# The folds of the rotary cross projection as three fp16 products instead of fp32 ones

**Profiler page.** The page is one execution under the profiler, slowest core; times in us unless marked ns, Lnnn a source line. Parts: engine busy times, 40 slices in busy tenths (PEclk is TensorE's granted clock), DMA queues, the critical chain, the costliest instruction groups (busy, mean ns, idle before and its releaser), DMA issues. The chain is left out here.

```text
span 740.7 us, 15816 instructions
## 1 busy us (share of the span) xinstructions
PE 675.4 (91%) x5517; PEld 453.4 (61%) x5517; DVE 583.6 (79%) x1142; ACT 421.8 (57%) x1324; POOL 384.9 (52%) x340
## 2 busy tenths in 40 slices
PE   8998999997576799999997999799999999999987
PEld 4674676796244454444444776477777777776754
DVE  4568889766888766676767898988888898889787
ACT  2668787555677322322357885355656566665675
POOL 1502855291355153344685553556666778767312
PEclk9999999999989699999999999999999999999999
DMA  8564000300000324410000000023422212121001
GB/s 240 146 201 180 1 2 2 97 7 0 1 2 0 90 86 114 165 37 1 25 19 1 2 2 1 22 65 101 140 85 59 64 46 66 45 65 24 1 8 51
DMA packets 33606, 41.96 MB, mean 57 GB/s; under 512 B 15104, under 2 KB 23296, under 8 KB 32640
## 3 DMA queue, kind: packets, MB, share of 16 engines
q1 hardware_dynamic: 32304, 39.95, 18.1%
q10 hardware_dynamic: 1232, 1.11, 0.5%
HBM read 40.00 MB, written 1.05 MB: 55 GB/s over the span
## 5 line engine op out<-in xcount | busy, mean ns | idle before, releaser
L2469 POOL TENSOR_TENSOR ra_direct<-ra_direct,ra_crossed 128x512 f32<-128x512 f32 x64 | 81.1, 1268 | 71.3 <-DVE ra_crossed L2655 71.0
L2655 DVE SCALAR_TENSOR_TENSOR ra_crossed<-bank,ra_bias,ra_sin 64x512 f32<-64x512 f32 x128 | 96.0, 750 | 1.9
L1871 POOL TENSOR_TENSOR r_turned<-r_times_a,r_times_b 128x1024 f32<-128x1024 f32 x24 | 56.4, 2348 | 65.6 <-DVE r_times_b L2093 65.6
L852 POOL TENSOR_TENSOR c_probs<-c_probs,c_inverse 128x512 f32<-128x512 f32 x32 | 33.2, 1039 | 58.3 <-DVE c_inverse L879 58.3
L2604 ACT ACTIVATE ra_probs_t<-bank 64x256 f32<-64x256 f32 x64 | 24.2, 378 | 63.5 <-PE bank L2543 63.1
L2612 ACT ACTIVATE ra_probs<-ra_masked,ra_neg_max 128x64 f32<-128x64 f32 x128 | 42.9, 336 | 17.8 <-DVE ra_neg_max L2675 17.5
L2179 POOL TENSOR_TENSOR ra_w_lo<-ra_raw,ra_w_hi 128x768 f16<-128x768 f32 x32 | 52.7, 1646 | 0.0
L816 ACT ACTIVATE c_probs<-bank,c_neg_max 128x128 f32<-128x128 f32 x128 | 45.6, 384 | 11.5 <-DVE c_neg_max L870 11.4
L58 PE MATMUL bank<-xt_hi,ra_w_hi 128*128 128x512 f16 x128 | 49.3, 385 | 0.9 <-PEq L1815 0.9
L58 PE MATMUL bank<-xt_hi,ra_w_lo 128*128 128x512 f16 x128 | 49.0, 383 | 0.0
L58 PE MATMUL bank<-xt_lo,ra_w_hi 128*128 128x512 f16 x128 | 49.0, 383 | 0.0
(11 more groups left out here) (313 smaller groups left out, 2204.3 us busy)
## 6 DMA issues: line engine op xcount, KB each, us to landing
ra_raw<-l_attn_w_dram SPq DMA_DIRECT2D x32, 384.0 KB, 3.0
wq<-l_wq_dram SPq DMA_DIRECT2D x16, 256.0 KB, 3.5
wo<-l_wo_dram SPq DMA_DIRECT2D x16, 256.0 KB, 3.9
wkcq<-l_wkcq_dram SPq DMA_DIRECT2D x16, 192.0 KB, 3.1
ra_wo<-l_attn_wo_dram SPq DMA_DIRECT2D x1, 2048.0 KB, 10.6
wqr<-l_wqr_dram SPq DMA_DIRECT2D x16, 96.0 KB, 3.1
x_res<-x_dram ACTq DMA_DIRECT2D x4, 256.0 KB, 4.6
wkv<-l_wkv_dram SPq DMA_DIRECT2D x16, 64.0 KB, 2.8
```

What stands on the lines that cost most here:

```text
L852: nc.gpsimd.tensor_tensor(out=probs[u][:, at, :], in0=probs[u][:, at, :], in1=inverse[u][:, at].unsqueeze(2).broadcast_to([P, HP, L]), op= ...
L1871: nc.gpsimd.tensor_tensor(out=turned[k % 3][:], in0=times_a[k % 2][:], in1=times_b[k % 2][:], op=ALU.add).then_inc(rotated, 1)
L2469: nc.gpsimd.tensor_tensor(out=direct[e][k][:], in0=direct[e][k][:], in1=crossed[k][:], op=ALU.add).then_inc(roped, 1)
L2655: ins = nc.vector.scalar_tensor_tensor(dst[out_lo:out_lo + rows].rearrange("p t (b s) -> p (t b) s", b=2), src[lo:lo + rows], bias[e][lo:l ...
```

**Starting point.**

| what | value |
|---|---|
| median of 3 runs | 740.38 us |
| the profiled execution's own time | 742.42 us |
| its span | 740.7 us |
| TensorE matmul busy | 675.4 us (91%) |
| VectorE busy | 583.6 us (79%) |
| ScalarE busy | 421.8 us (57%) |
| GpSimd busy | 384.9 us (52%) |
| mean granted TensorE clock | 0.976 |
| busy from 308 to 328 us: TensorE, VectorE, ScalarE, GpSimd | 19.85, 12.06, 5.36, 9.33 us |
| busy from 368 to 388 us: the same | 18.67, 13.47, 9.04, 18.91 us |

**Computes.**

```python
q_hk = (hidden_q @ Wq.T).reshape(Bv, Sv, H, K)
q_big = jnp.einsum('bshk,hkq->bshq', q_hk, w_kc_q)
q_big = _apply_rope(q_big, sin_q[None, :, None, :], cos_q[None, :, None, :])
q_r = jnp.einsum('bshq,hqr->bhsr', q_big, W_qr)
k_r = jnp.einsum('bld,hdr->bhlr', kv_r, W_kr)
scores = jnp.einsum('bhsr,bhlr->bhsl', q_r, k_r)
attn = jax.nn.softmax(scores, axis=-1)
```

**Patch.** The fold weights and `turned` are split into fp16 high and low parts. ScalarE writes `turned_hi`; GpSimd writes the first half of `turned_lo` and VectorE the second half. A fold is then three fp16 products per fp32 one. It is issued behind the second big product of step k instead of ahead of it. `turned` has two buffers instead of three, and the fp32 fold weights one instead of two. ScalarE's and VectorE's new steps, and VectorE's splits of the latent banks, are placed as the diff shows. The first probabilities of the attention use the room of a big weight instead of a tile of their own.

```diff
--- before.py
+++ after.py
@@ -1820,15 +1820,20 @@
         big_hi = [m.big_hi0, sb("big_hi1", [P, CC, 2, NCH * P], F16)]
         big_lo = [m.big_lo0, sb("big_lo1", [P, CC, 2, NCH * P], F16)]
 
-        fold_outer = [m.fold_outer0, sb("fold_outer1", [P, 2, 2, P])]
-        fold_inner = [m.fold_inner0, sb("fold_inner1", [P, 2, DC])]
+        fold_outer, fold_inner = m.fold_outer0, m.fold_inner0
+        outer_hi, outer_lo = ([sb(f"outer_{n}{v}", [P, 2, 2, P], F16) for v in range(2)] for n in ("hi", "lo"))
+        inner_hi, inner_lo = ([sb(f"inner_{n}{v}", [P, 2, DC], F16) for v in range(2)] for n in ("hi", "lo"))
 
         times_a = [sb(f"times_a{r}", [P, 2, TH * P]) for r in range(2)]
         times_b = [sb(f"times_b{r}", [P, 2, TH * P]) for r in range(2)]
-        turned = [sb(f"turned{r}", [P, 2, TH * P]) for r in range(3)]
+        turned = [sb(f"turned{r}", [P, 2, TH * P]) for r in range(2)]
+        turned_hi, turned_lo = ([sb(f"turned_{n}{r}", [P, 2, TH * P], F16) for r in range(2)] for n in ("hi", "lo"))
         table_a, table_b = sb("table_a", [P, NCH, 2, S]), sb("table_b", [P, NCH, 2, S])
 
-        tables, cleared = g.sem("r1_tables"), g.sem("r1_cleared")
+        tables = g.sem("r1_tables")
+        split_high, split_low = g.sem("r1_split_high"), g.sem("r1_split_low")
+        turned_high = g.sem("r1_turned_high")
+        pool_turned_low, dve_turned_low = g.sem("r1_pool_turned_low"), g.sem("r1_dve_turned_low")
         g_done, g_hi, g_lo = g.sem("r1_g_done"), g.sem("r1_g_hi"), g.sem("r1_g_lo")
         a_done, a_kept = g.sem("r1_a_done"), g.sem("r1_a_kept")
         o_done, o_high, o_kept = g.sem("r1_o_done"), g.sem("r1_o_high"), g.sem("r1_o_kept")
@@ -1850,7 +1855,8 @@
             return [flat[:, v * PAIRS * P:(v + 1) * PAIRS * P].rearrange("p (n b s) -> p n b s", n=PAIRS, b=2)
                     for v in range(2)]
 
-        room = {"probs": [sb("probs0", [P, PAIRS, L])[:], wide(times_a[0])],
+        first_probs = m.big0[:].rearrange("p v c w n -> p (v c w n)").bitcast(F32)[:, 0:PAIRS * L]
+        room = {"probs": [first_probs.rearrange("p (n l) -> p n l", n=PAIRS), wide(times_a[0])],
                 "probs_t": [wide(times_b[0]), wide(times_a[1])],
                 "ctx_hi": contexts(times_b[1]), "ctx_lo": contexts(turned[0])}
         ln = g.ln1
@@ -1864,12 +1870,14 @@
         @block.gpsimd
         def _(pool):
             ln.rstd(pool, 2)
-            nc.gpsimd.memset(fold_outer[1][:], 0.0).then_inc(cleared, 1)
             for k in range(STEPS):
                 pool.wait_ge(multiplied, 2 * k + 2)
-                wait(pool, folded, k - 2)
-                nc.gpsimd.tensor_tensor(out=turned[k % 3][:], in0=times_a[k % 2][:], in1=times_b[k % 2][:],
+                wait(pool, dve_turned_low, k - 1)
+                nc.gpsimd.tensor_tensor(out=turned[k % 2][:], in0=times_a[k % 2][:], in1=times_b[k % 2][:],
                                         op=ALU.add).then_inc(rotated, 1)
+                pool.wait_ge(turned_high, k + 1)
+                nc.gpsimd.tensor_tensor(out=turned_lo[k % 2][:, 0, :], in0=turned[k % 2][:, 0, :],
+                                        in1=turned_hi[k % 2][:, 0, :], op=ALU.subtract).then_inc(pool_turned_low, 1)
                 at = k - (STEPS - PER_QUAD)
                 if 0 <= at < 2:
                     split_rotary_low(nc, g, pool, at, at)
@@ -1959,23 +1967,28 @@
                 if k < 2:
                     pe.wait_ge(ln.ready, 3 + k)
                 if unit % 2 == 0 and k % NCH == 0:
-                    wait(pe, a_kept, unit // 2)
-                pe.wait_ge(rotated, k + 1)
+                    pe.wait_ge(split_low, 2 * (unit // 2 + 1))
+                pe.wait_ge(pool_turned_low, k + 1)
+                pe.wait_ge(dve_turned_low, k + 1)
+                hi, lo = turned_hi[k % 2], turned_lo[k % 2]
                 if c == 1:
+                    parts = split_factors(inner_hi[v], inner_lo[v], hi, lo)
                     for w in range(2):
-                        for e in range(2):
-                            rows, cols = slice(e * HD, (e + 1) * HD), slice((1 - e) * HD, (2 - e) * HD)
-                            mm = nc.tensor.matmul(latent_bank[e][cols, :], fold_inner[v][rows, w, :],
-                                                  turned[k % 3][rows, w, :], start=False, stop=(w == 1),
-                                                  skip_group_check=True)
+                        for j, (inner, moving) in enumerate(parts):
+                            for e in range(2):
+                                rows, cols = slice(e * HD, (e + 1) * HD), slice((1 - e) * HD, (2 - e) * HD)
+                                mm = nc.tensor.matmul(latent_bank[e][cols, :], inner[rows, w, :],
+                                                      moving[rows, w, :], start=False,
+                                                      stop=(w == 1 and j == len(parts) - 1), skip_group_check=True)
                     mm.then_inc(folded, 1)
                 else:
                     e = c // 2
                     wait(pe, q_lo, 4 * unit - 2 + 2 * e)
+                    factors = []
                     for w in range(2):
-                        mm = nc.tensor.matmul(latent_bank[e][:], fold_outer[v][:, w, e, :], turned[k % 3][:, w, :],
-                                              start=(w == 0), stop=(w == 1))
-                    mm.then_inc(folded, 1)
+                        factors += split_factors(outer_hi[v][:, w, e, :], outer_lo[v][:, w, e, :],
+                                                 hi[:, w, :], lo[:, w, :])
+                    accumulate(nc, latent_bank[e][:], factors).then_inc(folded, 1)
 
             for k in range(STEPS):
                 quad, place = k // PER_QUAD, k % PER_QUAD
@@ -1985,9 +1998,9 @@
                     ln.transpose(pe, 2)
                 if k == 1:
                     ln.transpose(pe, 3)
+                big(k, 1)
                 if k >= 2:
                     fold(k - 2)
-                big(k, 1)
                 if quad + 1 < QUADS:
                     if place in (0, 2):
                         multiply_g(quad + 1, place // 2)
@@ -2016,15 +2029,24 @@
 
             def keep_a(quad):
                 act.wait_ge(a_done, quad)
-                wait(act, folded, PER_QUAD * (quad - 1))
-                if quad == 1:
-                    act.wait_ge(cleared, 1)
-                v = quad % 2
-                nc.scalar.activation(fold_inner[v][:], a_bank[:, :, 1, :], ACT.Copy)
+                act.wait_ge(split_low, 2 * quad)
+                nc.scalar.activation(fold_inner[:], a_bank[:, :, 1, :], ACT.Copy)
                 for c, p0, rows, side in KEPT:
-                    e = nc.scalar.activation(fold_outer[v][p0:p0 + rows, :, c // 2, side * DC:(side + 1) * DC],
+                    e = nc.scalar.activation(fold_outer[p0:p0 + rows, :, c // 2, side * DC:(side + 1) * DC],
                                              a_bank[p0:p0 + rows, :, c, :], ACT.Copy)
                 e.then_inc(a_kept, 1)
+
+            def split_fold(quad):
+                v = quad % 2
+                wait(act, a_kept, quad)
+                wait(act, folded, PER_QUAD * (quad - 1))
+                nc.scalar.activation(outer_hi[v][:], fold_outer[:], ACT.Copy).then_inc(split_high, 1)
+                nc.scalar.activation(inner_hi[v][:], fold_inner[:], ACT.Copy).then_inc(split_high, 1)
+
+            def turn_high(k):
+                act.wait_ge(rotated, k + 1)
+                wait(act, folded, k - 1)
+                nc.scalar.activation(turned_hi[k % 2][:], turned[k % 2][:], ACT.Copy).then_inc(turned_high, 1)
 
             def keep_o(quad):
                 act.wait_ge(o_done, quad + 1)
@@ -2040,10 +2062,14 @@
 
             keep_o(0)
             ln.high(act, 2)
+            act.wait_ge(g.r1_first_kept, 1)
+            split_fold(0)
             for k in range(STEPS):
                 quad, place = k // PER_QUAD, k % PER_QUAD
                 if k == 1:
                     ln.high(act, 3)
+                if k:
+                    turn_high(k - 1)
                 if place % NCH == 1 and k >= NCH:
                     for side in range(2):
                         high(k // NCH - 1, side)
@@ -2052,6 +2078,8 @@
                         keep_g(quad + 1, place // 2)
                     if place == 3:
                         keep_a(quad + 1)
+                    if place == 4:
+                        split_fold(quad + 1)
                     if place == 5:
                         keep_o(quad + 1)
                 at = k - (STEPS - PER_QUAD)
@@ -2059,6 +2087,7 @@
                     split_rotary_high(nc, g, act, at, at, 1)
                 elif at >= 2:
                     split_output_high(nc, g, act, at - 2)
+            turn_high(STEPS - 1)
             for q in range(2):
                 att.exponentials(act, 0, q)
             for side in range(2):
@@ -2103,6 +2132,18 @@
```

(29 more changed lines are left out.)

**Predicted.** Steps 0 to 17 were taken as bound by TensorE, the last quad as paced by GpSimd. The terms -6.5 + 9.6 + 1.6 + 1.5 gave about +6 us: 746 us, range 738 to 753.

**Outcome.** The edit cost 2.8% of the run time.

| | before | after |
|---|---|---|
| median of 3 runs | 740.38 us | 762.03 us (759.56 to 764.04) |
| ratio to before | | 1.028 (95%: 1.0249 to 1.0311) |
| span of the profiled execution | 740.7 us | 760.4 us |

A forecast was written before the change was run, and what follows sets the result against it.

The forecast's parts named there:

- The direction: Whole kernel: slower, about +6 us; chance of slower by over 0.5% 0.60, within 0.5% 0.26, faster 0.14.
- the mechanism in the last quad: Last quad, adds 18 to 23: GpSimd already sets the pace, so its longer step with weight splits lengthens the quad.
- TensorE's saving: Outer folds, steps 0 to 17: fp16 saves some 0.6 us each with gaps, about 11 us over 18 folds.
- 6.5 us saved in the first three quads: First three quads: net saving counted after the longer chain of engines and VectorE's late rotation, -6.5 us.
- a GpSimd step of 4.75 us: GpSimd per step: add 2.35, wait for ScalarE 1.04, half subtract about 1.1 us; 4.75 us with the waits.
- TensorE's 5 us: TensorE per step: the time it would need with the weight products after the change, 5 us.
- VectorE's lateness: VectorE: query splits wait on a fold behind the second big product, so its next rotation comes late; no separate size.
- The last quad: Add 18 to add 23: five steps at 4.75 us plus 9.65 us of splits, 33.4 us, 9.6 us more.
- Behind add 23: After the last add: 2.2 us of high and low part against 0.6 us saved on the fold, +1.6 us.
- the softmax: Behind add 23: first softmax queues behind the high and low parts on ScalarE and VectorE, about 1.5 us more.
- The way to the other side: TensorE keeps 11 us, the two-step distance absorbs part of GpSimd's last quad, the softmax hides: about 735 us.
- The rival: Experiments' theory B: fold and VectorE order causes the loss; old order would give 745 to 752 us; no chance stated.

**Why the prediction was wrong.**

**The direction held, and the mechanism in the last quad; in the first three quads both failed.** The forecast was 746 us, 6 us slower, in a range of 738 to 753; the kernel took 762.03 us, 21.65 us slower (ratio 1.028). The main cause of the outcome is that splitting the turned tokens hangs a serial chain on GpSimd: add, wait for ScalarE's high part, subtract half a tile, and in the last quad a weight split. There a step with a weight split of 128x1024 went from about 4.4 us (adds at 369.00 and 373.39 us) to 7.21 us. From the start of GpSimd's add 18 to that of add 23 (the 24 adds counted from 0) it took 35.1 us instead of 23.8. With GpSimd's subtract left out the kernel took 745.73 us, 16.3 us less; with VectorE's half left out 752.71 us, 9.3 us less; with the whole split left out and the same six fp16 products per fold 733.68 us. So the fp16 folds gain 8.1 us, and the split with its hand-offs costs 28.4 us. The kernel before took 740.38 us beside the kernel after and 741.8 to 741.9 us beside these runs, so these differences hold to some 1.5 us.

**TensorE's saving.** About 11 us over 18 folds (0.6 us each) were expected if nothing else binds. With the split left out the first three quads took about 91.6 us from the first add to add 18 in place of 98.6: 7.0 us, 0.39 us per fold. The term was sized too high: from start to start an fp16 fold measures 1.39 us, not 1.29, against 1.72 us before.

**The step that failed: 6.5 us saved in the first three quads.** They lost 2.8 us instead (98.6 to 101.4), 9.3 us off, the largest miss. The forecast held one average against another, a GpSimd step of 4.75 us just under TensorE's 5 us, and so let TensorE set the pace. The traces show two things in its place.

First, a step at the forecast size saves nothing. The terms of the step were right for GpSimd alone, 2.35 + 1.17 + 1.15 us. With VectorE's half left out its adds did follow each other at 4.64 us in most steps, and yet the three quads took 98.6 us, as before the change: all of the 6.5 us were gone. One step of each quad took 8.55 us (345.24 to 353.79 us): ScalarE's high part came 0.8 us later than usual, and the next add waited 2.62 us for VectorE's rotation. In the kernel after, too, VectorE came late once per quad, behind its splits of the latent banks and of the fold weights, and GpSimd stood idle (2.62 us before the add at 324.93 and again before that at 358.40 us). The prediction had named VectorE's lateness, but gave it no price of its own. Without the split of the turned tokens it came too (5.25 us idle before 350.83 us), and the next add followed after 2.3 us and made it good; with the chain on GpSimd the next add came only 5.53 us later (358.40 to 363.93), so that the time was lost. This is read from the traces; no run changed the lateness alone.

Second, GpSimd's step was not of that size. VectorE's half runs at the same moment, released by the same high part, and then GpSimd's subtract takes 1.66 us (starts at 374.14 and 374.18 us), or the next add 2.73. The steps in which GpSimd waited for ScalarE alone took 4.6 to 5.5 us (5.14 from 275.40 to 280.54 us), and the five of a quad 25.6 us together. With the one late step a quad took 33.47 us (adds 6 and 12 at 297.00 and 330.47 us), no less than the 33.5 us that lay between the first outer folds of two quads before the change (264.7 and 298.2 us). Leaving VectorE's half out gave back the remaining 2.8 of the 9.3 us.

How the 9.8 us between the 91.6 without the split and the 101.4 divide between waiting, VectorE's own time and the stretching isn't settled; left out one at a time, GpSimd's half gives back 4.6 us of it and VectorE's 2.8.

**The last quad.** 9.6 us more were expected, 11.3 measured. The mechanism held: GpSimd's serial step sets the pace there. The stretched subtract was missing, 0.5 us in each of five steps; a part of it was covered because the step was counted a little too long, as the run without VectorE's half shows, whose last quad took 32.6 us where 33.4 had been forecast.

**Behind add 23.** 1.6 us for the high and low part less a shorter fold, and 1.5 us for the softmax, were expected; the way from add 23 to the next stage's rotation grew by 2.8 us (82.0 to 84.8). The sum held, its terms did not, so that part is luck. The last fold began 2.8 us later behind add 23 than before (5.21 us after its start instead of 2.40) and wasn't shorter but longer, 2.70 us instead of 1.86, in a stretch with a granted clock of 0.50 (398 to 408 us). So it ended 3.6 us later, not 1.6, and later work made up for a part of that. How much the clock costs in the whole isn't shown: without GpSimd's half the last fold ran at full clock (granted clock 1.00 from 380 to 390 us), and the way was 84.8 us too.

**What was in no term.** The first add already began 1.9 us later in the profiled run (260.60 to 262.53). In the other six kernels, which all have the new preamble, that start lies between 258.4 and 262.2 us, around the 260.60 of before, so no run shows it to be an effect of the change. With 2.8 + 11.3 + 2.8 it makes the 18.9 us by which the next stage's first rotation starts late (465.0 to 483.9), out of 19.7 us between the profiled spans. The other 2 us of the 21.65 are the profiled execution before, which took 742.42 us where the median is 740.38.

**The way to the other side**, 735 us, asked for a last quad that absorbs GpSimd's work in the two steps between rotation and fold. It can't: the end of the quad is GpSimd's own last add, whatever lead the others have. 733.68 us came only with the split gone. The rival that the new order (fold behind the second big product, VectorE's splits later) costs the time is refuted: with the old order of both and the splits kept the kernel took 775.72 us, 13.7 us more.

**What to carry to other kernels.**

Count a split into high and low parts as a chain of hand-offs, not as three small loads: the engine that adds, waits and subtracts pays the other engine's time too, and in a stretch where it already sets the pace (here GpSimd, 18.91 us busy of 20) all of it goes to the end. Don't hold the average step of one engine against that of another: a chain without slack can't make good a step that comes late once, and here a GpSimd step of 4.64 us against a forecast need of 5 us on TensorE saved nothing. Where the split goes matters as much as its size: moving GpSimd's half a step later removed its wait for ScalarE and made the kernel 7.6 us slower, because the fold's lead of two steps was used up. Before believing a gain on the busiest engine, run the cheaper operation with its preparation left out; here that would have shown an upper bound of 8.1 us against a preparation that costs 28.4 us.

**What the runs showed of the hardware.**

VectorE and GpSimd hold each other up when VectorE's operation reads two SBUF tensors. Before the change, VectorE's rotations read a PSUM bank and an SBUF table beside the adds, and all 24 adds lasted 2338 to 2358 ns. With the low part all on VectorE the adds had a median of 3261 ns and its 128x1024 subtract, `turned` less `turned_hi`, lasted 1207 to 3366 ns. One such pair, in the run without GpSimd's half:

```profile
368.06 0.68 DVE L2142 TENSOR_TENSOR r_turned_lo<-r_turned,r_turned_hi 128x512 f16<-128x512 f32 x1
...
368.23 2.75 POOL L1876 TENSOR_TENSOR r_turned<-r_times_a,r_times_b 128x1024 f32<-128x1024 f32 x1 [1.54 <-DVE r_times_b L2119]
```

The subtract starts 0.17 us before the add and isn't delayed (0.68 us); the add lasts 0.40 us longer than its 2.35, about what was left of the subtract. In the kernel after, VectorE's 128x128 subtract of the fold weights counted 2.44 us where it met an add (262.96 us, the add ran from 262.53 to 265.26) and 0.28 us where GpSimd was idle (288.73 us).

The Trainium skill, page "SBUF — State Buffer", section "Who interferes with whom", says that VectorE's `tensor_tensor` with both inputs in SBUF contends with GpSimd's reads, and its section "SBUF: two separate sides" that whichever starts first holds the shared port pair for the whole instruction. By that rule, whichever of the two starts second is late by what is left of the first; this case's trace agrees (the add is 0.40 us late, and VectorE goes on to its next operation 0.43 us behind the add's start).
